# A graph network's flux pass: one flux term and the running sum in PSUM, the message product by tile from PSUM

### What is the reference?

```python
def _L2_gnn_ref(x, e, nvec, edge_index, flux_Wh, ..., a_Wh, a_bh, a_Wo, a_bo, a_ln_w, a_ln_b):
    x_send = x[src]
    x_recv = x[dst]
    fs = _mlp(x_send, flux_...)            # three relu layers, a linear one, layer norm; per node
    fr = _mlp(x_recv, flux_...)
    flux_send = jnp.einsum('ecd,ed->ec', fs.reshape(n_e, c, SPACEDIM), nvec)
    flux_recv = jnp.einsum('ecd,ed->ec', fr.reshape(n_e, c, SPACEDIM), nvec)
    a_ws = _mlp((x_send + x_recv) * 0.5, a_...)   # the same kind of network, per edge
    flux = 0.5 * (flux_send + flux_recv) - 0.5 * a_ws * (x_send - x_recv)
    agg = jax.ops.segment_sum(flux, dst, num_segments=x.shape[0])
    return x + agg
```

### What does the change do?

One scaled flux term goes to an SBUF buffer of two slots, the other to PSUM bank 2, where VectorE adds the first to it in place. The final add reads that bank. The message product no longer reads the normed output from SBUF: it is eight operations, one per tile, that read the network's output bank and multiply by the reciprocal root and the message at once. The normed output is still written. The two inner layers of the network both use bank 1. ScalarE first writes the eight terms for SBUF, then waits until the bank's previous sum has been read, and writes the other eight.

```diff
-            ft = s.take([2 * 512]).rearrange("p (g k d) -> p g k d", k=2, d=D)
-            fl = [s.take([512]).rearrange("p (g d) -> p g d", d=D) for u in range(2)]
+            ft1 = [s.take([512]).rearrange("p (g d) -> p g d", d=D) for u in range(2)]
...
+            hbank, fl = bank[1], bank[2].rearrange("p (g d) -> p g d", d=D)
...
                     def flux_sum(g):
                         v.wait_ge(f1, done(g))
-                        prior(v, v_ready, g, 2)
-                        v.tensor_tensor(fl[g.slot(2)], ft[:, :, 0, :], ft[:, :, 1, :], ALU.add).then_inc(f_ready, 1)
+                        v.tensor_tensor(fl, ft1[g.slot(2)], fl, ALU.add).then_inc(f_ready, 1)
...
-                        v.wait_ge(t_ready, done(g))
                         prior(v, v_ready, g, 1)
-                        v.tensor_tensor(ub, out[:, :, D:2 * D], s.rows[g.slot(s.slots)][:, :, CM:CM + D], ALU.mult
-                                        ).then_inc(u_ready, 1)
+                        for j in range(G):
+                            c = (j % UT) * P + (j // UT) * D
+                            ins = v.scalar_tensor_tensor(out=ub[:, j, :], in0=bank[ybank[g.slot(2)]][:, c:c + D],
+                                                         scalar=rstd[:, j:j + 1], in1=s.rows[g.slot(s.slots)][:, j, CM:CM + D],
+                                                         op0=ALU.mult, op1=ALU.mult)
+                        ins.then_inc(u_ready, 1)
                         v.wait_ge(u_ready, done(g))
                         v.wait_ge(f_ready, done(g))
-                        v.tensor_tensor(out[:, :, 0:D], ub, fl[g.slot(2)], ALU.add).then_inc(v_ready, 1)
+                        v.tensor_tensor(out[:, :, 0:D], ub, fl, ALU.add).then_inc(v_ready, 1)
...
-                        pe.matmul(bank[1 + i][:, :], abd[i][:, :], (h1b, h2b)[i], start=True, stop=True).then_inc(out, 1)
+                        pe.matmul(hbank, abd[i][:, :], (h1b, h2b)[i], start=True, stop=True).then_inc(out, 1)
...
                         prior(pe, t_ready, g, 2)
+                        prior(pe, u_ready, g, 2)
...
-                    def flux_scaled(g, a, b):
+                    def flux_scaled(g):
                         r = s.rows[g.slot(s.slots)]
                         act.wait_ge(nv_ready, done(g))
-                        prior(act, f_ready, g, 1)
-                        for j in range(a, b):
-                            for k in range(2):
-                                ins = act.activation(ft[:, j, k, :], r[:, j, CF + k * D:CF + (k + 1) * D], ACT.Copy,
-                                                     scale=r[:, j, WR + k:WR + k + 1])
-                        if b == G:
-                            ins.then_inc(f1, 1)
+                        prior(act, f_ready, g, 2)
+                        for j in range(G):
+                            act.activation(ft1[g.slot(2)][:, j, :], r[:, j, CF + D:CF + 2 * D], ACT.Copy, scale=r[:, j, WR + 1:WR + 2])
+                        prior(act, v_ready, g, 1)
+                        for j in range(G):
+                            ins = act.activation(fl[:, j, :], r[:, j, CF:CF + D], ACT.Copy, scale=r[:, j, WR:WR + 1])
+                        ins.then_inc(f1, 1)
```

More of the change, by code:

```diff
@@ L2722, in _, with relu @@
                 def _(act):
-                    def relu(g, i, src_bank, to, ready, used, out):
+                    def relu(g, i, z, to, ready, used, out):
                         act.wait_ge(ready, done(g))
                         prior(act, used, g, 1)
-                        act.activation(to, bank[src_bank][:, :], ACT.Relu, bias=ab[:, i:i + 1]).then_inc(out, 1)
+                        act.activation(to, z, ACT.Relu, bias=ab[:, i:i + 1]).then_inc(out, 1)
                     def square(g):
@@ L2752, in step @@
                         if g := at(2):
-                            relu(g, 1, 1, h2b, m1, m2, h2)
+                            relu(g, 1, hbank, h2b, m1, m2, h2)
                         if g := at(3):
@@ L2756, in step @@
                         if g := at(2):
-                            relu(g, 2, 2, h3b, m2, y, h3)
+                            relu(g, 2, hbank, h3b, m2, y, h3)
                         if g := at(2):
-                            flux_scaled(g, 0, G)
+                            flux_scaled(g)
                         if g := at(1):
-                            relu(g, 0, zbank[g.slot(2)], h1b, turned, m1, h1)
+                            relu(g, 0, bank[zbank[g.slot(2)]], h1b, turned, m1, h1)
                     wticks(act, step)
```

### Where does the old version spend its time?

One profiled execution on the slowest core, in us unless ns is written; L12 is line 12 of the kernel. 1 busy time (PEld: TensorE's weight loads), 2 busy tenths in 40 slices (PEclk: granted clock), 3 DMA queues, 4 the chain that ended last, 5 costly groups with the idle time before them and its releaser, 6 DMA issues. The chain is left out here.

```text
span 3030.9 us, 51857 instructions
## 1 busy us (share of the span) xinstructions
PE 1916.9 (63%) x13242; PEld 1537.4 (51%) x13242; DVE 1687.1 (56%) x4587; ACT 1460.9 (48%) x5964; POOL 1554.3 (51%) x1600
## 2 busy tenths in 40 slices
PE   1155557998478898787877774255555555555553
PEld 1122225997366676666656664244444444444442
DVE  4999997457344444545444444255555555555544
ACT  0133332002366556656665640066666666666660
POOL 0300000000577777777777740177777777777750
PEclk9799999999698878989898976555555555555555
DMA  1000000001455555555555530222222222222210
GB/s 46 6 6 0 0 0 1 2 2 48 123 144 144 141 142 141 142 142 143 142 144 143 144 84 19 60 69 70 69 68 70 67 70 67 70 69 68 69 43 12
DMA packets 157107, 226.54 MB, mean 75 GB/s; under 512 B 79654, under 2 KB 118597, under 8 KB 157013
## 3 DMA queue, kind: packets, MB, share of 16 engines
q0 software_dynamic: 62720, 180.33, 21.7%
q1 hardware_dynamic: 94293, 45.09, 5.5%
HBM read 215.83 MB, written 9.43 MB: 74 GB/s over the span
## 5 line engine op out<-in xcount | busy, mean ns | idle before, releaser
L2504 POOL DMA_INDIRECT mem<-rows_d,src_i x784 | 766.3, 977 | 255.9 <-issue 238.2
L2504 POOL DMA_INDIRECT mem<-kv_d,src_i x784 | 742.2, 947 | 297.9 <-issue 238.6
L3007 ACT ACTIVATE mem<-mem 128x16 f32<-128x16 f32 x3136 | 632.7, 293 | 3.2
L2726 ACT ACTIVATE mem<-psum,ab 128x512 f32<-128x512 f32 x294 | 201.6, 686 | 402.3 <-PE psum L2673 246.8
L2744 ACT ACTIVATE mem<-mem 128x64 f32<-128x64 f32 x1568 | 383.7, 336 | 0.0
L2988 PE MATMUL psum<-ident,mem 8*128 8x8 f32 x784 | 183.2, 358 | 271.5 <-DVE mem L2925 271.5
L2988 PEld LDWEIGHTS psum<-ident,mem 8*128 8x128 f32 x784 | 174.0, 322 | 297.9 <-DVE mem L2925 297.9
L2698 PEld LDWEIGHTS psum<-mem 128*128 128x128 f32 x1568 | 276.4, 208 | 94.5 <-issue 87.3
L1195 PE MATMUL psum<-mem 128*125 128x500 bf16 x784 | 208.8, 389 | 180.0 <-DVE mem L1182 141.0
L2591 DVE TENSOR_REDUCE mem<-mem 128x8 f32<-128x512 f32 x98 | 67.4, 688 | 422.2 <-ACT mem L2731 422.2
L2673 PE MATMUL psum<-mem,abd 128*128 128x512 f32 x392 | 240.0, 697 | 85.1 <-ACT mem L2726 85.1
(11 more groups left out here) (330 smaller groups left out, 3027.7 us busy)
## 6 DMA issues: line engine op xcount, KB each, us to landing
mem<-rel_d SPq DMA_DIRECT2D x392, 64.0 KB
mem<-rows_d,src_i POOLq DMA_INDIRECT x784
mem<-kv_d,src_i POOLq DMA_INDIRECT x784
win<-split_d SPq DMA_DIRECT2D x392, 7.5 KB
mem<-flag_d SPq DMA_DIRECT2D x196, 8.0 KB
rows_d<-agg SPq DMA_DIRECT2D x3, 627.0 KB
rows_d<-hid SPq DMA_DIRECT2D x3, 627.0 KB
mem<-rows_d SPq DMA_DIRECT2D x1, 1562.5 KB
```

What stands on the lines that cost most here:

```text
L2504: pool.indirect_dma_start(self.rows[u][:, j, 0:self.width], None, self.tab, bass.IndirectOffsetOnAxis(ap=src_i[:, c:c + 1], axis=0)).then_ ...
L2726: act.activation(to, bank[src_bank][:, :], ACT.Relu, bias=ab[:, i:i + 1]).then_inc(out, 1)
L3007: ins = act.activation(out[:, j, c], r[:, j, D + h * HD:D + (h + 1) * HD], ACT.Copy, scale=out[:, j, D + h:D + h + 1])
```

### How fast was the old version?

| | before |
|---|---|
| median of 3 runs | 3034.43 us |
| profiled execution | 3035.99 us |
| its span | 3030.9 us |
| TensorE matmul busy | 1916.9 us (63%) |
| VectorE busy | 1687.1 us (56%) |
| GpSimd busy | 1554.3 us (51%) |
| ScalarE busy | 1460.9 us (48%) |

### What happened to the run time?

Change in run time: -0.68%.

The changed kernel takes 3012.57 us (median of 6 runs, 3011.14 to 3019.21) against 3034.49 us before (6 runs). The ratio is 0.9932, with a 95% interval of 0.9919 to 0.9945: 21.9 us less. The profiled execution after took 3019.21 us, with a span of 3014.3 us, and was the slowest of the six; the spans of the others lie between 3008.6 and 3010.4 us.

A forecast was written before the change was run, and what follows sets the result against it. The prediction took GpSimd's gathers to set the flux pass's pace: 784 x 0.030 = 23.5 us saved from 3034.49 us, with the product's extra time absorbed by VectorE's wait, gave 3011 us, range 3005 to 3032.

The forecast's parts named there:

- GpSimd's gathers pace the flux pass: Flux pass: 784 row gathers of 977 ns, 238.2 us of issue gaps, and GpSimd waits for almost nothing else.
- VectorE's length does not count: Flux pass: VectorE waits 4.75 us per group for ScalarE, so work added or removed there is worth nothing by its length.
- 784 gathers times the 30 ns: Flux pass: if the hold goes, each gather falls from 977 to the attention pass's 947 ns, 23.5 us together.
- The step that failed: Flux pass: the final add of two SBUF operands keeps GpSimd out of SBUF, stretching about one gather a group.
- The product in eight pieces: VectorE's message product: 1.6 us in place of 0.69 us, at 0.20 us per tiny operation, absorbed by the wait.
- The 4.75 us that the prediction gave for this wait: VectorE's wait for ScalarE in each flux-pass group, said to absorb the longer product.
- ScalarE's second eight copies: They wait for VectorE's result of the group before, which should come while the first eight copies run.
- The strongest way to the other side: Mixed PSUM and SBUF operations also hold gathers: one more stretched 0.2 us per group, 20 us, 3054 us; slower given 0.10.

### Why was the prediction right, and where its reading was not?

- **What set the time.** The prediction said that GpSimd's gathers pace the flux pass and that VectorE's length does not count. Right. The gathers went from 977 to 947 ns, 766.3 to 742.4 us together, while VectorE got 78.6 us more work, and the kernel went from 3034.49 to 3012.57 us. With 2.1 us more VectorE work a group from PSUM it stayed at 3011.82 us.
- **The main cause.** A gather that starts while VectorE runs an operation with two SBUF inputs waits for that operation's end and then needs 0.82 us, in place of 0.945 us in all. The kernel before had three such 512-wide operations a group, and 107 of 784 gathers were stretched (over 0.97 us long), by 25.2 us together, 103 of them under these three; with one operand of each in PSUM 11 were, by 1.2 us, and none under the three. Two kernels that add the same three products to the changed one show it: 3032.23 us with both inputs in SBUF and 81 gathers stretched under them, 3011.82 us with one input in PSUM and none stretched under them.
- **The size.** The prediction took 784 gathers times the 30 ns by which they were longer than the attention pass's, 23.5 us, and said 3011 us. The gathers gave 23.9 us; the medians differ by 21.9 us, and 3012.57 us was measured. In the two profiled executions the flux pass, from its first gather to the end of its last, is 24.0 us shorter (1004.9 to 980.9), and the work from there to the attention pass's first gather is 5.2 us longer (163.75 to 168.94). Of that, 2.5 us came while the last groups drained (28.3 to 30.7 us). TensorE's granted clock in this drain was 0.68 of full speed before, so partly at the upper of its two levels (2.4 GHz), and 0.50 after, all of it at the lower (1.2 GHz); ahead of it the engine had been busy for 140.1 of 180 us at 0.95 before, and for 135.5 of 160 us at 0.88 after. The other 2.7 us came behind the drain. What cost the 5.2 us is not shown: with the product alone changed the kernel lost 4.6 us in the same place, with the clock at 0.67 in the drain. The profiled execution after was the slowest of its six, so the median run may have lost less there; how much was not measured.
- **The step that failed.** The prediction read the stretched gathers as held by the final add, because their ends came 0.09 to 0.10 us after its end. That was a coincidence of two fixed distances: the gather ended 0.82 us after the product's end, and the final add ends 0.73 us after the product. Both gathers that the prediction named had started under the product, before the final add began. The flux sum showed that it could not be a hold late in the gather: it began 0.1 to 0.55 us into 49 gathers of the kernel before, and none was stretched. With the product alone put back, and the final add reading PSUM, the kernel took 3024.32 us and 44 gathers were stretched under the product. The time still came out, because the change took the two SBUF inputs from all three operations and the 30 ns a gather did not depend on which of them held it; with the hold put down to the wrong operation, that is luck in part.
- **The other terms.** The product in eight pieces was put at 1.6 us from a tiny operation's 0.20 us, and measured 1.61 us; VectorE's wait took it up. The 4.75 us that the prediction gave for this wait was that of one group: the mean over the 98 was 4.3 us before (422.2 us in all) and 3.6 us after (356.8 us). ScalarE's second eight copies did not wait, as predicted. The strongest way to the other side, that mixed PSUM and SBUF operations hold a gather too, did not happen: none of the gathers whose start falls under the changed operations is stretched.
- **What the halves are worth.** Neither half of the change has a fixed price. With the product changed alone, the kernel took 3036.63 us, no less than the kernel before beside it (3035.88 us), as the final add and the flux sum then met more of the gathers' starts (21.2 us of stretching in place of 10.7). With the flux sum and the final add changed alone, it took 3024.32 us, about half of the whole gain.

### What carries over to other kernels?

Where GpSimd issues indirect DMAs back to back and sets the pace, look for gathers that are longer than the rest, and for a VectorE operation that was running when they started; moving one of its two SBUF inputs to PSUM is worth more there than making VectorE's work shorter. Match a stretched instruction against what ran at its start as well as at its end, and test the match on cases where only one of the two holds: two operations at a fixed distance will both fit. Change all operations of the kind before judging the gain, for those left can meet the starts that the others leave free: here one of three changed gave nothing, two gave about half.

### What did the runs show of the hardware that was not expected?

- The hold acts at the gather's start alone. A two-SBUF-input operation that begins over 0.1 us into a gather neither stretches it nor is stretched: the flux sum of the kernel before kept its 0.69 us beside the 49 gathers, and none of them was stretched.
- In the other direction, VectorE's scalings and compares from SBUF to SBUF (TENSOR_SCALAR, one tensor input) are held by a gather, but only from its middle on. In the kernel before, at 1153.21 us of the span, the scaling of the variance (L2593) took 0.40 us in place of 0.17 and ended at 1153.61, when the gather from 1152.67 ended (0.94 us). All 22 of these small scalings (L2593 and L2599) that began 0.52 to 0.65 us into a gather there ended within 0.01 us of its end; those that began in its first 0.51 us took their usual 0.17 to 0.20 us. The end may again be a neighbour at a fixed distance: the bf16 compare, 0.35 us long when free, took 0.50 to 0.54 us when it began 0.52 to 0.56 us into a gather, and ended 0.11 to 0.12 us after it. The Trainium skill, SBUF — State Buffer, section "Who interferes with whom", says that this kind of operation can take both shared ports in its fast mode and that the one that issues first keeps them for the whole instruction. The lengthening fits that; that nothing was held in the gather's first half does not.
- The same section of the Trainium skill infers that operations with two inputs do not stall the making of descriptors, because that needs the write side only. The kernel with three extra products from SBUF shows the gather stalled by them all the same, 81 gathers by 20.8 us, at the gather's start. A read of the indices at that point would fit, but no run here shows it.
